# Taking diagonals as they come, and a turn and a product by halves, between a Sinkhorn mixing and an attention

## The diff under test

The product of the weights is released four half steps sooner. ScalarE copies all four parts of `combined` before it makes its diagonals. TensorE takes the eight diagonals in the order 0, 5, 1, 2, 6, 3, 4, 7 (0 to 4 are ScalarE's, 5 to 7 GpSimd's). The keep-clock products wait for the second part of `combined` instead of the end of the Sinkhorn part, and their numbers go from 4, 6, 4 to 6, 3, 1. The turn, the copy to `xT` and the query product are done in two halves of the columns, into banks of their own, and the query product uses four banks instead of three.

```diff
@@ -126,9 +126,9 @@
 
 ROW_TILES = {4: (0, 2), 5: (2, 4), 6: (4, 6), 7: (6, 8), 8: (8, SLOT_TILE), DOWN_PIECE: (SLOT_TILE, NF)}
 
-COMBINE_AT = HALF_STEPS - 32
-
-WARM_START, WARM_MIX, WARM_STATS, WARM_TURN = 6, 4, 6, 4
+COMBINE_AT = HALF_STEPS - 36
+
+WARM_START, WARM_MIX, WARM_STATS, WARM_TURN = 6, 6, 3, 1
 
 
 def split_product(pe, out, a_hi, a_lo, b_hi, b_lo, start, stop):
@@ -987,13 +987,15 @@
         Y_BANK, ENTRIES_AT = 3, 64
         base_sum = ps[0:T, BRANCH_BANK, :].rearrange("p (n c) -> p n c", c=SW)
         PAIR_BANK, POOL_DIAGS = 3, 3
+
+        PAIR_ORDER = (0, 5, 1, 2, 6, 3, 4, 7)
         pair_sum = ps[0:T, PAIR_BANK, 0:HALF]
         scaled_entries = ps[0:T, TERM_BANK, ENTRIES_AT:ENTRIES_AT + 16].rearrange("p (i j) -> p i j", j=STREAMS)
 
         LINES_AT, LINES = 64, STREAMS * (STREAMS + 1)
         row_lines, col_lines = (ps[0:T, bank, LINES_AT:LINES_AT + LINES] for bank in (ROW_BANK, LOGIT_BANK))
         matrix = entries[:, 1:, 1:]
-        F_BANKS, QBK_BANK = (0, 1, 2, 0), 7
+        F_BANKS, QBK_BANK, MIXED_BANKS, IDLE_BANK = (0, 1, 2, 5), 7, (7, 6), 4
 
         RSTD_AT, DOT_AT = NK * T, NK * T + T
         SCORE_BANKS, TURN_BANKS, SUM_BANKS, HALF_BANKS = (4, 5, 6), (0, 1, 2), ((3, 0), (7, 1), (4, 5)), (2, 6)
@@ -1158,16 +1160,17 @@
                                              ACT.Copy).then_inc(terms_ready, 1)
 
                 for k in range(NK):
-                    if k == NK - 1:
-                        act.wait_ge(sunk, 1)
-                        for n in range(len(pair_diags) - POOL_DIAGS):
-                            i, j = pair_diags[n]
-                            nc.scalar.activation(diag_place(n), s.ident[0:T, 0:T], ACT.Copy, scale=sink[:, i, j:j + 1]).then_inc(act_diag_ready, 1)
-                        s.estimate_root(act, s.mv[:, 1:2], s.eps[:, :], s.var_ready, 3, 6)
                     act.wait_ge(combine_done, k + 1)
                     nc.scalar.activation(combined[:, k, :], ps[:, COMBINE_BANKS[k], :], ACT.Copy).then_inc(combined_ready, 1)
-                act.wait_ge(s.rows_turned, 3)
-                nc.scalar.activation(xT[:, :, :], s.turned(ROW_BANK), ACT.Copy).then_inc(s.xT_ready, 1)
+                act.wait_ge(sunk, 1)
+                for n in range(len(pair_diags) - POOL_DIAGS):
+                    i, j = pair_diags[n]
+                    nc.scalar.activation(diag_place(n), s.ident[0:T, 0:T], ACT.Copy, scale=sink[:, i, j:j + 1]).then_inc(act_diag_ready, 1)
+                s.estimate_root(act, s.mv[:, 1:2], s.eps[:, :], s.var_ready, 3, 6)
+                for h in range(2):
+                    pair = slice(h * NK // 2, (h + 1) * NK // 2)
+                    act.wait_ge(s.rows_turned, 3 + h)
+                    nc.scalar.activation(xT[:, pair, :], ps[:, MIXED_BANKS[h], 0:2 * T].rearrange("p (k t) -> p k t", t=T), ACT.Copy).then_inc(s.xT_ready, 1)
                 for m in range(NK):
                     act.wait_ge(f_ready, m + 1)
                     nc.scalar.activation(f_hi[:, m, :], f[:, m, :], ACT.Identity, bias=bias_terms[:, 0, m:m + 1]).then_inc(f_hi_ready, 1)
@@ -1187,7 +1190,7 @@
                     half = s.xn[:, h * HALF:(h + 1) * HALF]
                     nc.scalar.activation(half, half, ACT.Identity, bias=shift[:, :]).then_inc(halves_left, 1)
                 for h in range(2):
-                    act.wait_ge(s.rows_turned, 4 + h)
+                    act.wait_ge(s.rows_turned, 5 + h)
                     nc.scalar.activation(x_hi[:, 2 * h:2 * h + 2, :], turned_half(h), ACT.Copy).then_inc(x_hi_ready, 1)
                 s.estimate_root(act, s.mv[:, 1:2], s.eps[:, :], s.var_ready, 4, 8)
                 nc.scalar.activation(s.x[:, :], s.xn[:, :], ACT.Identity, bias=kept_mean[:, :]).then_inc(x_kept, 1)
@@ -1435,42 +1438,48 @@
                 pe.wait_ge(last_base_ready, 1)
                 pe.wait_ge(combined_ready, 1)
                 pe.matmul(pair_sum, s.ident[0:T, 0:T], s.x[:, HALF:D], start=True, stop=False)
-                pe.wait_ge(sunk, 1)
-                s.keep_clock(pe, ROW_BANK, WARM_MIX)
-                for n, (i, j) in enumerate(pair_diags):
+                pe.wait_ge(combined_ready, 2)
+                s.keep_clock(pe, IDLE_BANK, WARM_MIX)
+                for at, n in enumerate(PAIR_ORDER):
+                    i, j = pair_diags[n]
                     if n < len(pair_diags) - POOL_DIAGS:
                         pe.wait_ge(act_diag_ready, n + 1)
                     else:
                         pe.wait_ge(pool_diag_ready, n + 1 - len(pair_diags) + POOL_DIAGS)
                     mm = pe.matmul(pair_sum[:, (i - PAIR) * SW:(i - PAIR + 1) * SW], diag_place(n), xn_streams[:, j, :], start=False,
-                                   stop=n == len(pair_diags) - 1)
+                                   stop=at == len(pair_diags) - 1)
                 mm.then_inc(pair_mixed, 1)
                 pe.wait_ge(product_ready, 1)
                 pe.wait_ge(ones_ready, 1)
                 for k in range(NK):
                     pe.matmul(ps[0:T, QBK_BANK, DOT_AT:DOT_AT + 1], ones[:, 0:T], bias_product[:, k:k + 1], start=k == 0, stop=k == NK - 1)
-                s.keep_clock(pe, COMBINE_BANKS[1], WARM_STATS)
-                for k in range(NK):
-                    if k < NK // 2:
-                        pe.wait_ge(s.rows_ready, 3)
-                    else:
-                        pe.wait_ge(s.rows_ready, 4)
-                    mm = pe.transpose(ps[:, ROW_BANK, k * T:(k + 1) * T], s.xn[:, k * 128:(k + 1) * 128], ident[0:T, 0:T])
-                mm.then_inc(s.rows_turned, 1)
-                s.keep_clock(pe, COMBINE_BANKS[1], WARM_TURN)
-                pe.wait_ge(s.xT_ready, 2)
+                s.keep_clock(pe, IDLE_BANK, WARM_STATS)
+
+                def turn_mixed(h):
+                    pe.wait_ge(s.rows_ready, 3 + h)
+                    for k in range(h * NK // 2, (h + 1) * NK // 2):
+                        mm = pe.transpose(ps[:, MIXED_BANKS[h], k % 2 * T:(k % 2 + 1) * T], s.xn[:, k * 128:(k + 1) * 128], ident[0:T, 0:T])
+                    mm.then_inc(s.rows_turned, 1)
+
+                def query(m, h):
+                    for k in range(h * NK // 2, (h + 1) * NK // 2):
+                        mm = pe.matmul(ps[:, F_BANKS[m], 0:T], combined[:, k, m * 128:(m + 1) * 128], xT[:, k, :], start=k == 0, stop=k == NK - 1)
+                    return mm
+
+                turn_mixed(0)
+                s.keep_clock(pe, IDLE_BANK, WARM_TURN)
                 pe.wait_ge(combined_ready, NK)
                 pe.wait_ge(terms_ready, 1)
+                pe.wait_ge(s.xT_ready, 2)
+                query(0, 0)
+                turn_mixed(1)
+                for m in range(1, NK):
+                    query(m, 0)
+                pe.wait_ge(diag_ready, 1)
+                pe.matmul(ps[:, ROW_BANK, RSTD_AT:RSTD_AT + T], ones[0:T, :], rstd_diag[:, :], start=True, stop=True).then_inc(rstd_spread, 1)
+                pe.wait_ge(s.xT_ready, 3)
                 for m in range(NK):
-                    if m == NK - 1:
-                        pe.wait_ge(f_ready, 1)
-                    for k in range(NK):
-                        if (m, k) == (0, NK // 2):
-
-                            pe.wait_ge(diag_ready, 1)
-                            pe.matmul(ps[:, ROW_BANK, RSTD_AT:RSTD_AT + T], ones[0:T, :], rstd_diag[:, :], start=True, stop=True).then_inc(rstd_spread, 1)
-                        mm = pe.matmul(ps[:, F_BANKS[m], 0:T], combined[:, k, m * 128:(m + 1) * 128], xT[:, k, :], start=k == 0, stop=k == NK - 1)
-                    mm.then_inc(f_done, 1)
+                    query(m, 1).then_inc(f_done, 1)
                 pe.wait_ge(piece_lo, NK)
                 def score(c):
                     f0, n = SB[c]
```

## The program it belongs to

```python
x = x + jnp.tanh(g_xattn[0]) * _L0_xattn_ref(_layernorm(x), ctx_4096, ...)
x = x + jnp.tanh(g_ffn[0])   * _L0_ffn_ref(_layernorm(x), ...)          # mixing of 4 streams of 128
x = x + jnp.tanh(g_xattn[1]) * _L1_xattn_ref(_layernorm(x), ctx_4096, ...)
x = x + jnp.tanh(g_ffn[1])   * _L1_ffn_ref(_layernorm(x), ...)

# in _L0_ffn_ref: H_res is a 4x4 matrix for each row of x, from 50 Sinkhorn iterations
H_res = (1.0 - g) * I + g * sinkhorn_log(H_res_logits)
x_mixed = jnp.einsum('btij,btjc->btic', H_res, x_streams)
return (x_mixed + y_distributed).reshape(B, T, nC)

# in _L1_xattn_ref
Q = jnp.einsum('btx,dx->btd', text, Wq) + bq
K = jnp.einsum('bpx,dx->bpd', features, Wk) + bk
attn = jax.nn.softmax(jnp.einsum('btd,bpd->btp', Q, K) * scale, axis=-1)
return jnp.einsum('btp,bpd->btd', attn, features)
```

## Baseline

| | |
|---|---|
| time of the kernel before | 276.95 us, median of 3 runs (276.9 to 278.59) |
| the profiled execution's own time | 277.35 us |
| its span, slowest of 8 cores | 275.5 us (274.3 to 275.5) |
| TensorE busy | 248.3 us, 90% |
| VectorE busy | 165.8 us, 60% |
| ScalarE busy | 150.9 us, 55% |
| GpSimd busy | 126.5 us, 46% |
| mean granted TensorE clock of each core | 0.918 to 0.919 |

### Its profile

The page is one execution under the profiler, slowest core; times in us unless marked ns, Lnnn a source line. Parts: engine busy times, 40 slices in busy tenths (PEclk is TensorE's granted clock), DMA queues, the critical chain, the costliest instruction groups (busy, mean ns, idle before and its releaser), DMA issues. The chain is left out here.

```text
span 275.5 us, 3839 instructions; the slowest of 8 cores (274.3 to 275.5 us)
## 1 busy us (share of the span) xinstructions
PE 248.3 (90%) x1324; PEld 208.4 (76%) x1324; DVE 165.8 (60%) x488; ACT 150.9 (55%) x306; POOL 126.5 (46%) x76
## 2 busy tenths in 40 slices
PE   6899999999999999999999749596099999999995
PEld 5798999997988898888797434496034697866795
DVE  2667335644689574773543588888888754474221
ACT  4678755162387675775886458154645234475120
POOL 8255583375046544653433009575789300056500
PEclk9999999999999999999999975555559999999999
DMA  6994340019200000000000089967762207700001
GB/s 146 294 310 168 115 113 23 0 39 331 89 0 2 0 0 2 1 0 0 2 0 1 4 246 314 278 256 259 247 213 86 88 0 207 204 0 2 0 0 30
DMA packets 9834, 28.06 MB, mean 102 GB/s; under 512 B 1448, under 2 KB 4080, under 8 KB 9432
## 3 DMA queue, kind: packets, MB, share of 16 engines
q1 hardware_dynamic: 9816, 27.83, 32.6%
HBM read 27.62 MB, written 0.20 MB: 101 GB/s over the span
## 5 line engine op out<-in xcount | busy, mean ns | idle before, releaser
L486 POOL TENSOR_TENSOR a_early<-a_p,a_early 128x400 fp32r<-128x400 f32 (+1 forms) x31 | 35.4, 1144 | 46.9 <-ACT a_early L597 46.8
L665 DVE TENSOR_REDUCE a_maxima<-ps 100x1 f32<-100x384 f32 (+1 forms) x64 | 34.6, 555 | 13.5 <-PE ps L805 12.4
L1104 POOL TENSOR_TENSOR t_halves<-t_raw,t_halves 128x1024 fp32r<-128x1024 f32 (+2 forms) x9 | 22.8, 2552 | 30.7 <-ACT t_halves L1130 25.4
L606 ACT ACTIVATE a_p<-ps 128x400 f32<-128x400 f32 (+1 forms) x52 | 26.1, 502 | 17.3 <-PE ps L138 16.7
L597 ACT ACTIVATE a_early<-a_p 128x400 fp32r<-128x400 f32 (+1 forms) x52 | 27.4, 529 | 0.0
L1433 PE MATMUL ps<-t_raw 128*128 128x512 f32 x32 | 17.0, 698 | 10.0 <-DVE t_factors_u L1261 10.0
L805 PE MATMUL ps<-a_k_hi,a_q_hi 96*100 96x384 f32 (+1 forms) x64 | 22.1, 349 | 0.3 <-DVE a_maxima L665 0.2
L649 DVE TENSOR_TENSOR a_k_lo<-ps,a_k_hi 96x384 fp32r<-96x384 f32 (+3 forms) x24 | 13.4, 558 | 13.7 <-ACT a_k_hi L530 13.6
L1433 PEld LDWEIGHTS ps<-t_raw 128*128 128x128 f32 x32 | 7.1, 225 | 19.2 <-DVE t_factors_u L1261 10.1
L467 POOL TENSOR_TENSOR a_wq_lo<-a_raw,a_wq_hi 128x1536 fp32r<-128x1536 f32 x4 | 14.0, 3512 | 15.4 <-ACT a_wq_hi L565 15.4
L136 PE MATMUL ps<-a_wkv_hi,a_early 128*128 128x384 f32 (+2 forms) x58 | 20.2, 349 | 0.0
(11 more groups left out here) (296 smaller groups left out, 662.3 us busy)
## 6 DMA issues: line engine op xcount, KB each, us to landing
a_raw<-in_wqT SPq DMA_DIRECT2D x4, 768.0 KB, 6.3
a_raw<-in_woT SPq DMA_DIRECT2D x1, 3072.0 KB, 12.0
t_rows<-in_ctx SPq DMA_DIRECT2D x5, 512.0 KB, 7.7
t_raw<-in_ctxT SPq DMA_DIRECT2D x3, 722.0 KB, 7.3
t_raw<-in_wgT SPq DMA_DIRECT2D x3, 688.0 KB, 6.4
a_raw<-in_ctxT SPq DMA_DIRECT2D x8, 192.0 KB, 7.7
t_raw<-in_wdT SPq DMA_DIRECT2D x1, 1536.0 KB, 8.5
t_rows<-in_wuT SPq DMA_DIRECT2D x2, 688.0 KB, 6.6
```

What stands on the lines that cost most here:

```text
L486: nc.gpsimd.tensor_tensor(p_lo[0:n, g % P_RING, :], p[0:n, g % P_RING, :], p_hi[0:n, g % P_RING, :].bitcast(F32), ALU.subtract).then_inc(p ...
L606: nc.scalar.activation(p[0:n, g % P_RING, :], ps[0:n, SCORE_BANKS[g % S_BANKS], 0:GT], ACT.Exp, scale=scale).then_inc(exp_done, 1)
L665: nc.vector.tensor_reduce(maxima[:, i * G + g, c:c + 1], ps[0:T, turn_bank(use), 0:CHUNKS[c][1]], AX.X, ALU.max).then_inc(rough_max, 1)
L1104: nc.gpsimd.tensor_tensor(low, of, high.bitcast(F32), ALU.subtract).then_inc(piece_lo, 1)
```

## On the chip

| | median of the launch | spans of the cores |
|---|---|---|
| before | 277.26 us (276.84 to 278.59) | 274.3 to 275.5 us in the profiled execution |
| changed | 279.2 us (276.4 to 280.5, and one execution of 296.53) | 273.1 to 277.3 us in the profiled execution |

The account below looks back on a forecast made before the run. TensorE was taken to end the chain of waits, then VectorE's own chain to bind. Losing the 0.86 us wait and starting the query product sooner ended TensorE's work 1.9 us earlier: 275.1 us, range 274.3 to 276.8.

Parts of the forecast that it names:

- The product ends near 215.2 us and leaves the path: Weights' product on TensorE: four half steps, about 2.1 us, sooner; if about 0.7 us later, still hidden behind VectorE.
- The strongest way to the other side: TensorE idles between 217 and 221.6 us, clock halves: about 4 us more against 1.9 less, 279 us; slower by over 1%: 0.06.
- The whole 0.86 us that VectorE waits goes: VectorE's wait for the diagonal products before its second-half statistics: all 0.86 us vanishes, then VectorE's own chain binds.
- The turn and the product by halves bring some 1.0 us: After the first half's centring: query product begins near 221.6 instead of 223.55 us; TensorE's work from there about 4.0 against 3.9.
- 1.9 us in all: TensorE's work through the query product ends near 225.6 instead of 227.48 us, and everything behind moves along.

## Review

### Why the prediction was wrong

The main cause of the measured outcome: releasing the weights' product four half steps sooner leaves TensorE without work ahead of the mixing's diagonals, in the profiled execution for 1.55 and 1.91 us on two cores, and there the granted clock falls from 1.00 to 0.50 (2.4 to 1.2 GHz) in the turn and the query product. These two cores lost 4.2 and 2.9 us up to the first score. Of all core spans 28 of 152 had so low a mean clock (under 0.9165) and took 276.2 to 278.7 us where the others took 273.7 in the middle, and the slowest of eight cores sets the time: 279.2 us against 277.26. With seven more keep-clock products in the stretch and the rest as changed, 0 of 80 spans were so and the launch took 276.93 us; with the release alone put back it was 0 of 72 and 277.11 us; with the release alone moved in the kernel before it was 8 of 80 and 279.3 us. What decides which core falls is open.

The step that failed: the early end of the product was put at no cost, as the product then only leaves the path. It costs an idle stretch ahead of the first diagonal, and behind that the lower clock, 2.9 to 4.2 us on a core; with seven products more in the stretch the launch was some 2 us shorter.

The steps of the prediction, each in a few words:

- The product ends near 215.2 us and leaves the path; if it ends later, that hides behind VectorE. It did leave the path. But it ended 1.6 to 3.2 us ahead of the Sinkhorn part, mostly more than the 1.6 of the forecast, which took the 17.0 us product of the slowest core; on the other cores before it took 15.8 to 16.9. What an early end costs was not asked. The filling behind it has a fixed length of 1.5 us, and the diagonals come 0.46 us after the Sinkhorn part at the soonest.
- The strongest way to the other side: TensorE idles in pieces between 217 and 221.6 us, the clock falls, about 4 us more, 279 us. This is what happened in the main: up to 4.2 us on a core, 279.2 us for the launch. But it was held so unlikely that the range stopped at 276.8, and slower by over 1% got 0.06; measured it was 0.57%. The place was off too: the stretch that mattered lies ahead of the first diagonal (214.90 to 216.45 us on core 3), since filling it alone ended the falls. And eight cores each have their own chance: with 28 of 152 spans fallen, 18 of 19 executions had at least one. That 279 us came so near is partly luck, as two errors offset each other: the gain was 1.0 us on most cores and not 1.9, and a fall could cost less than 4 us (2.9 on core 4).
- The whole 0.86 us that VectorE waits goes. It did on the core that was read (core 5: 4.68 us from the end of the Sinkhorn part to the centred first half became 3.71). But that was one of two cores where the product ended behind the Sinkhorn part. Core 7 of before waited 0.25 us, and there the same distance was 4.07 us before, against 3.71 on an undisturbed core of the changed kernel: 0.36. For the launch the term was over-sized.
- The turn and the product by halves bring some 1.0 us. Over-sized: from the centred first half to the first score it went from 5.78 to 5.16 us, 0.62. The query product begins 1.0 us after the centring as forecast, but it lasts 4.18 us where 4.0 was forecast (3.93 before), and the first score no longer starts 0.2 us ahead of its modelled end.
- 1.9 us in all. From the end of the Sinkhorn part to the first score 10.46 us became 8.87 on core 5, 1.59; on most cores 9.85 became 8.87, 0.98. The one execution without a fallen core took 276.4 us, 0.9 under before. So even without the fall the point forecast of 275.1 was 1.3 us too low: two late cores had been the slowest, and once they gained more than the rest, the rest set the time.

The granted clock was 0.50 in the sparse Sinkhorn stage, 1.00 behind it under the dense product, and 0.50 again behind an idle stretch on some cores. The Trainium skill says in TensorE: Matmul & The Clock Gate, Part 1, that the engine's clock gate goes by how busy the array has been recently, and that throttled is its default. The traces agree in that the lower clock stands where TensorE had little work or none; yet on core 3 it stayed at 0.50 from 218 to 228 us, although the profile has TensorE busy for 9.96 of those 10 us.

### What to carry to other kernels

When a product on TensorE is moved away from a dependency that it used to meet, ask what TensorE does between its new end and the next work, on the core where it ends earliest, and size the filling to that. A fall in 28 of 152 core spans was enough to slow 18 of 19 launches, as the slowest of eight cores sets the time, so read the clock of every core and not the slowest core's page alone. Filling the stretch took the slowdown away, but left the launch only 0.2% under the kernel before. Read the durations of a sum from several cores as well: a wait that ends last on the slowest core may hardly exist on the others.

### What was not expected of the hardware

Cores in one execution, with the same program, part over a small difference: with idle stretches of 1.28 and 1.32 us cores 5 and 2 kept the clock, with 1.55 and 1.91 us cores 3 and 4 lost it. The length alone does not decide: 2.07 us (with the release alone moved in the kernel before) and 2.25 us (with no keep-clock products ahead of the diagonals) were seen without a fall, and 1.40 us (again with none) with one. Once down, the clock of core 3 was at 0.50 for ten microseconds and that of core 4 for some seven, both with TensorE busy nearly all the time.

In the two runs of the changed kernel without the keep-clock products ahead of the diagonals, each on a chip of its own, the traces show a granted clock of 0.81, between the two levels, on whole groups of cores, and the kernel before took 286.27 and 281.22 us there, against 277.4 us on the chip where the other experiments ran.
